# A vision-transformer tower on one core: the order of work on all engines written anew

**Trace summary.** The page is one execution under the profiler, slowest core; times in us unless marked ns, Lnnn a source line. Parts: engine busy times, 40 slices in busy tenths (PEclk is TensorE's granted clock), DMA queues, the critical chain, the costliest instruction groups (busy, mean ns, idle before and its releaser), DMA issues.

```text
span 331.7 us, 9823 instructions
## 1 busy us (share of the span) xinstructions
PE 304.7 (92%) x3902; PEld 231.1 (70%) x3902; DVE 280.6 (85%) x786; ACT 188.9 (57%) x322; POOL 85.3 (26%) x134
## 2 busy tenths in 40 slices
PE   7999999998998988987999989999799997999845
PEld 6787888886776776666657668767476676588324
DVE  3353899999999999999799989989098998599993
ACT  5234931046859456694376863678459455664623
POOL 6221000451123155144331023622113413032000
PEclk9999999999999999999899999999799998999989
DMA  7997035000000000000000000100000000001101
GB/s 277 420 422 287 0 102 184 0 1 3 2 0 0 4 2 2 2 4 4 2 0 2 3 4 0 59 9 3 4 2 2 2 0 5 3 4 65 65 1 63
DMA packets 5612, 16.70 MB, mean 50 GB/s; under 512 B 528, under 2 KB 2752, under 8 KB 5056
## 3 DMA queue, kind: packets, MB, share of 16 engines
q1 hardware_dynamic: 5344, 15.80, 12.6%
q10 hardware_dynamic: 224, 0.29, 0.2%
HBM read 13.99 MB, written 2.10 MB: 48 GB/s over the span
## 4 chain that ended last, share of the span: by engine, by line
DVE 47%; PE 40%; issue 8%; ACT 2%; POOL 1%; DMA 1%; DVEq 0%; SPq 0%; ACTq 0%; POOLq 0%
DVE o L965 17%; PE banks L616 8%; PE banks L624 7%; PE banks L672 6%; DVE stats L860 5%; DVE z L871 4%; PE banks L816 4%; DVE h L856 4%; PE banks L748 3%; PE banks L720 2%; DVE qs L1056 2%; PE banks L826 2%; PE banks L789 2%; DVE gated L1051 2%; PE banks L835 1%
## 5 line engine op out<-in xcount | busy, mean ns | idle before, releaser
L965 DVE SCALAR_TENSOR_TENSOR o<-v,taps,o 128x64 f32<-128x64 f32 (+14 forms) x240 | 73.3, 379 | 0.0
L672 PE MATMUL banks<-wp_sb,xT 128*128 128x256 f32 x192 | 46.1, 397 | 0.8 <-DMA xT<-in_x 0.8
L412 POOL TENSOR_SCALAR ve<-mv 128x2 f32<-128x2 f32 x32 | 7.9, 246 | 134.6 <-DVE mv L863 134.6
L672 PEld LDWEIGHTS banks<-wp_sb,xT 128*128 128x128 f32 x192 | 37.4, 199 | 6.7 <-DMA xT<-in_x 1.5
L624 PE MATMUL banks<-zT,mixer_sb 128*128 128x256 f32 x128 | 30.8, 385 | 0.0
L624 PE MATMUL banks<-zT,attn_sb 128*128 128x256 f32 x128 | 30.4, 384 | 0.0
L421 POOL TENSOR_TENSOR h<-h,by_row_sb 128x512 f32<-128x512 f32 x16 | 20.4, 1276 | 36.6 <-DVE z L871 36.6
L871 DVE TENSOR_SCALAR z<-h,mv,rstd 128x256 f32<-128x256 f32 x64 | 24.7, 430 | 4.4 <-POOL rstd L415 4.2
L624 PEld LDWEIGHTS banks<-zT,attn_sb 128*128 128x128 f32 x128 | 23.6, 190 | 4.5 <-issue 1.0
L508 ACT ACTIVATE hid<-banks,by_part_sb 128x256 f32<-128x256 f32 x64 | 24.9, 485 | 2.5 <-PE banks L708 2.4
L624 PEld LDWEIGHTS banks<-zT,mixer_sb 128*128 128x128 f32 x128 | 23.5, 190 | 3.6 <-issue 0.4
(11 more groups left out here) (152 smaller groups left out, 626.3 us busy)
## 6 DMA issues: line engine op xcount, KB each, us to landing
xT<-in_x SPq DMA_DIRECT2D x7, 768.0 KB, 4.9
out<-h SPq DMA_DIRECT2D x8, 256.0 KB, 2.1
q_blocks<-in_w_gate_up SPq DMA_DIRECT2D x1, 1024.0 KB, 9.0
gated<-in_w_gate_up SPq DMA_DIRECT2D x1, 1024.0 KB, 10.9
attn_sb<-in_attn SPq DMA_DIRECT2D x1, 1024.0 KB, 8.6
att_blocks<-in_w_down SPq DMA_DIRECT2D x1, 1024.0 KB, 8.7
wp_sb<-in_w_patch SPq DMA_DIRECT2D x3, 256.0 KB, 4.4
xT<-in_x SPq DMA_DIRECT2D x3, 256.0 KB, 4.8
```

The source lines that it names most:

```text
L672: ins = pe.matmul(banks.at("patch", c)[:, t * HID:(t + 1) * HID], xT[c % XT_BUFS][:, k, tok(t)], wp_sb[:, k, :], start=(k == 0), stop=(k = ...
L965: link(vec.scalar_tensor_tensor(dst[:, :, lag:], src[:, :, 0:SEQ - lag], tap, dst[:, :, lag:], ALU.mult, ALU.add))
```

**Timings so far.**

- time, median of 3 runs: 334.02 us (333.84 to 334.17)
- profiled execution: own time, span in the trace: 333.65 us, 331.7 us
- TensorE matmul busy: 304.7 us (92%), 3902 instructions
- TensorE weight load busy: 231.1 us (70%), 3902
- VectorE busy: 280.6 us (85%), 786
- ScalarE busy: 188.9 us (57%), 322
- GpSimd busy: 85.3 us (26%), 134
- chain that ended last, by engine: VectorE 47%, TensorE 40%, issue 8%, ScalarE 2%
- granted TensorE clock, mean: 0.979

**Computes.**

```python
h = patches @ W.T + b + pos_emb                      # 768 -> 256
h = h + attn0(layernorm(h))   # u, v = silu(x @ W_uv); u * causal_conv(taps, v) @ W_o, over 16 tokens
h = h + ffn0(layernorm(h))    # (gelu(x @ U1 @ V1 + b1) @ U2) @ V2 + b2, rank 64, inner 1024
h = h + attn1(layernorm(h))   # 16 heads of 16; scores centred, / mean abs, causal, relu ** 4, normalised
h = h + ffn1(layernorm(h))    # ternary weights, 8-bit activations: down(silu(gate(x)) * up(x)), inner 1024
```

**Patch.** All five lists are replaced. The words are the same ones, each once; their order and the bank numbers differ, and no code outside the lists is touched. The new order was computed with a model of the kernel that counts TensorE's instructions in blocks of 256 and when each block arrives. Of the long diff, the parts on the DMA queue, on TensorE (its beginning, a part of the middle, the late part) and on VectorE (its beginning and its end):

```diff
 SP_TEXT = """
-    xload.0 xload.1 lposb.0 lrest.0 lraw.0 xload.2 lmix.0 lattn.0 xload.3 ldown.0 llow.0 lv1.0 xload.4 xload.5
+    xload.0 xload.1 lmix.0 lposb.0 lraw.0 xload.2 lattn.0 xload.3 lv1.0 llow.0 ldown.0 lrest.0 xload.4 xload.5
     xload.6 xload.7 store.0 store.1 store.2 store.3 store.4 store.5 store.6 store.7
 PE_TEXT = """
-    patch.0:0 tturn0.0:1 patchb.0 tmm0.0 patch.1:2 patchb.1 tturn1.0 turn0.0:3 patch.2:4 tmm1.0 u.0:5 turn0.1:6
-    patchb.2 u.1:7 tturn2.0 v.0:0 tmm2.0 v.1:2 tturn3.0 turn0.2:3 wsum.0:5 tmm3.0 patch.3:6 u.2:4 patchb.3
+    patch.0:0 tturn0.0:1 patchb.0 tmm0.0 patch.1:2 patchb.1 tturn1.0 turn0.0:3 patch.2:4 tmm1.0 v.0:5 turn0.1:6
+    u.0:7 tturn2.0 v.1:0 tmm2.0 u.1:2 patchb.2 wsum.0:3 tturn3.0 patch.3:5 tmm3.0 patchb.3 turn0.2:6 patch.4:7
...
-    k.5:5 sumsb.4 g3.2:67 u1.6:0 turn1.7:2 ffa.6:56 u1.7:3 spread.4:01 q.5:2 ffb.6:45 u2.6:7 av.3:23 scores.5:01
-    u2b.6 sumsa.5:6 proj.3:4 sumsb.5 av.4:23 ffa.7:01 proj.4:5 spread.5:23 ffb.7:67 turn3.3:4 u2.7:0 v2.6:1
-    g0.3:56 u2b.7 g1.3:72 t4a.2:3 g2.3:45 v2.7:0 g3.3:71 turn3.4:3 t4b.2:6 vv.5:4 turn2.6:2 g0.4:57 k.6:3
-    g1.4:60 av.5:12 g2.4:45 proj.5:3 t4a.3:6 turn2.7:7 g3.4:12 t4b.3:4 k.7:5 q.6:6 q.7:7 vv.6:1 scores.6:34
-    turn3.5:0 vv.7:2 sumsa.6:5 scores.7:67 g0.5:10 sumsb.6 sumsa.7:3 g1.5:42 t4a.4:1 g2.5:67 spread.6:45 sumsb.7
-    t4b.4:0 g3.5:26 da.2:4 da.3:5 spread.7:23 av.6:67 db.2 proj.6:6 db.3 t4a.5:7 av.7:23 da.4:1 proj.7:4 t4b.5:0
-    da.5:6 db.4 db.5 turn3.6:7 g0.6:23 g1.6:50 g2.6:41 g3.6:76 turn3.7:2 g0.7:53 g1.7:40 g2.7:71 g3.7:26 t4a.6:5
+    g3.2:75 sumsa.3:6 turn2.4:1 wo.6:4 wo.7:2 turn2.5:3 k.4:7 k.5:0 q.4:5 q.5:1 vv.4:3 scores.4:45 vv.5:7
+    sumsb.3 sumsa.4:2 scores.5:01 t4a.2:3 turn1.6:4 spread.3:56 sumsb.4 t4b.2:3 u1.6:4 da.2:5 turn1.7:6
+    spread.4:23 db.2 u1.7:6 av.3:23 ffa.6:45 ffa.7:01 av.4:67 proj.3:2 ffb.6:34 ffb.7:56 sumsa.5:7 u2.6:2
+    sumsb.5 u2b.6 proj.4:3 turn3.3:4 u2.7:0 spread.5:12 u2b.7 g0.3:75 v2.6:6 g1.3:34 av.5:12 g2.3:07 turn3.4:3
+    g3.3:61 v2.7:2 g0.4:50 turn2.6:4 g1.4:36 proj.5:7 g2.4:15 k.6:4 g3.4:23 q.6:0 turn2.7:1 vv.6:5 k.7:4
+    scores.6:23 q.7:6 sumsa.6:0 vv.7:1 t4a.3:4 sumsb.6 t4b.3:7 scores.7:23 turn3.5:6 da.3:5 db.3 sumsa.7:4
+    g0.5:07 spread.6:12 g1.5:63 sumsb.7 g2.5:50 t4a.4:1 g3.5:27 av.6:56 t4b.4:3 spread.7:01 da.4:2 proj.6:4 db.4
+    t4a.5:7 av.7:56 da.5:3 t4b.5:0 proj.7:1 db.5 turn3.6:4 g0.6:72 g1.6:56 g2.6:04 g3.6:13 turn3.7:7 g0.7:50
...
 DVE_TEXT = """
-    tstat2.0 tnorm2.0 embed.2 tcopy2.0 z0.2 tcopy3.0 wmean.0 ttaps.0 conva.0 tb0.0 conva.1 tb1.0 convb.0 convb.1
-    convc.0 convc.1 convd.0 convd.1 gateo.0 gateo.1 embed.3 embed.4 addwo.0 addwo.1 z0.3 z0.4 conva.2 z1.0
+    tstat2.0 tnorm2.0 tcopy2.0 embed.2 wmean.0 tcopy3.0 z0.2 ttaps.0 conva.0 conva.1 convb.0 convb.1 convc.0
+    convc.1 convd.0 convd.1 gateo.0 gateo.1 tb0.0 embed.3 tb1.0 addwo.0 addwo.1 z0.3 z1.0 conva.2 z1.1 convb.2
...
-    fin.2 qn0.5 addproj.6 qn1.5 fin.3 q3.6 addproj.7 fin.4 fin.5 q3.7 m0.6 m1.6 m2.6 m3.6 qmax.6 m0.7 m2.7 m1.7
-    m3.7 qn0.6 qmax.7 qn1.6 qn0.7 qn1.7 fin.6 fin.7
+    mask.6 kpar.7 q3.5 vpar.6 den.6 vpar.7 qn0.4 mask.7 fin.3 qn1.4 smul.6 m0.5 m1.5 m2.5 den.7 m3.5 qmax.5
+    smul.7 qn0.5 addproj.6 qn1.5 fin.4 q3.6 addproj.7 fin.5 q3.7 m0.6 m2.6 m3.6 m1.6 qmax.6 m0.7 m2.7 m1.7 m3.7
+    qn0.6 qmax.7 qn1.6 qn0.7 qn1.7 fin.6 fin.7
```

More of the change, by code:

```diff
@@ L56 @@
 PE_TEXT = """
-    patch.0:0 tturn0.0:1 patchb.0 tmm0.0 patch.1:2 patchb.1 tturn1.0 turn0.0:3 patch.2:4 tmm1.0 u.0:5 turn0.1:6
-    patchb.2 u.1:7 tturn2.0 v.0:0 tmm2.0 v.1:2 tturn3.0 turn0.2:3 wsum.0:5 tmm3.0 patch.3:6 u.2:4 patchb.3
-    patch.4:7 v.2:0 patchb.4 patch.5:2 patchb.5 patch.6:5 wo.0:3 wo.1:1 patchb.6 patch.7:0 turn0.3:4 turn0.4:6
-    patchb.7 u.3:7 turn1.0:3 u.4:1 u1.0:4 turn0.5:6 turn1.1:2 v.3:5 u1.1:7 ffa.0:23 ffa.1:45 ffb.0:67 u.5:0
-    u2.0:2 ffb.1:67 u2b.0 wo.2:3 v.4:1 turn0.6:3 u2.1:4 v2.0:5 u2b.1 turn1.2:2 u.6:6 u1.2:7 v2.1:3 ffa.2:12
@@ L62 @@
[L62 to L66, removed]
@@ L67 @@
-    v.7:7 ffa.4:45 ffa.5:01 ffb.4:23 ffb.5:67 u2.4:4 t4a.0:5 av.2:23 t4b.0:5 u2b.4 proj.2:2 t4a.1:3 v2.4:5
-    t4b.1:0 u2.5:1 scores.3:67 u2b.5 sumsa.3:4 wo.6:3 v2.5:0 sumsb.3 turn2.4:5 da.0:1 da.1:6 k.4:7 spread.3:23
-    db.0 db.1 q.4:5 turn3.2:4 turn2.5:0 vv.4:7 g0.2:23 turn1.6:5 g1.2:41 scores.4:67 wo.7:2 sumsa.4:4 g2.2:31
-    k.5:5 sumsb.4 g3.2:67 u1.6:0 turn1.7:2 ffa.6:56 u1.7:3 spread.4:01 q.5:2 ffb.6:45 u2.6:7 av.3:23 scores.5:01
-    u2b.6 sumsa.5:6 proj.3:4 sumsb.5 av.4:23 ffa.7:01 proj.4:5 spread.5:23 ffb.7:67 turn3.3:4 u2.7:0 v2.6:1
@@ L77 @@
-    da.6:4 t4b.6:7 t4a.7:3 t4b.7:1 db.6 da.7:2 db.7
+    patch.0:0 tturn0.0:1 patchb.0 tmm0.0 patch.1:2 patchb.1 tturn1.0 turn0.0:3 patch.2:4 tmm1.0 v.0:5 turn0.1:6
+    u.0:7 tturn2.0 v.1:0 tmm2.0 u.1:2 patchb.2 wsum.0:3 tturn3.0 patch.3:5 tmm3.0 patchb.3 turn0.2:6 patch.4:7
+    v.2:0 patchb.4 u.2:2 patch.5:4 patchb.5 patch.6:3 wo.0:1 wo.1:6 patchb.6 patch.7:0 turn1.0:2 turn0.3:5
+    patchb.7 u1.0:1 turn1.1:6 v.3:2 u1.1:5 u.3:1 ffa.0:67 ffa.1:45 ffb.0:12 u2.0:6 turn0.4:7 u2b.0 ffb.1:12
+    v.4:7 u2.1:4 v2.0:5 u2b.1 u.4:6 v2.1:1 wo.2:2 wo.3:7 turn2.0:4 turn0.5:6 k.0:5 turn2.1:1 q.0:2 turn1.2:4
@@ new lines @@
+    k.1:6 u1.2:7 q.1:5 scores.0:12 vv.0:4 scores.1:67 sumsa.0:5 turn1.3:1 vv.1:2 u1.3:4 sumsa.1:1 sumsb.0
+    ffa.2:67 sumsb.1 v.5:4 spread.0:23 u.5:5 u2.2:6 ffb.2:23 turn0.6:7 av.0:45 turn0.7:0 wo.4:1 u2b.2
+    spread.1:23 proj.0:4 ffa.3:56 v2.2:7 av.1:01 u2.3:2 proj.1:3 ffb.3:45 turn3.0:6 v.6:0 u2b.3 g0.0:17
+    turn2.2:4 g1.0:53 turn1.4:6 g2.0:02 k.2:1 u1.4:4 q.2:5 turn3.1:6 g3.0:70 v.7:3 g0.1:21 scores.2:45 g1.1:67
+    sumsa.2:3 g2.1:20 v2.3:6 g3.1:45 wo.5:7 sumsb.2 vv.2:2 ffa.4:45 u.6:0 spread.2:67 u.7:3 ffb.4:45 t4a.0:6
@@ new lines @@
+    turn2.3:7 t4b.0:0 u2.4:3 da.0:6 av.2:12 db.0 turn1.5:7 u2b.4 u1.5:0 proj.2:4 ffa.5:12 k.3:5 ffb.5:67 q.3:3
+    v2.4:0 t4a.1:1 u2.5:2 t4b.1:5 u2b.5 da.1:4 turn3.2:6 db.1 g0.2:73 v2.5:1 g1.2:52 vv.3:0 g2.2:64 scores.3:23
+    g3.2:75 sumsa.3:6 turn2.4:1 wo.6:4 wo.7:2 turn2.5:3 k.4:7 k.5:0 q.4:5 q.5:1 vv.4:3 scores.4:45 vv.5:7
+    sumsb.3 sumsa.4:2 scores.5:01 t4a.2:3 turn1.6:4 spread.3:56 sumsb.4 t4b.2:3 u1.6:4 da.2:5 turn1.7:6
+    spread.4:23 db.2 u1.7:6 av.3:23 ffa.6:45 ffa.7:01 av.4:67 proj.3:2 ffb.6:34 ffb.7:56 sumsa.5:7 u2.6:2
@@ L78 @@
+    g1.7:12 g2.7:74 g3.7:36 t4a.6:5 da.6:1 t4b.6:7 t4a.7:3 t4b.7:0 db.6 da.7:4 db.7
 """
 ACT_TEXT = """
[L80 to L88, removed]
@@ L89 @@
-    s2.3 s3.3 xqt.4 gqb.2 zt2.6 s0.4 ke.6 s1.4 yt.5 s2.4 gqa.3 zt2.7 s3.4 gqb.3 ke.7 qe.6 qa.6 qe.7 qa.7 sabs.6
-    xqt.5 sqa.6 sqb.6 sabs.7 s0.5 madq.6 sqa.7 s1.5 sqb.7 s2.5 madq.7 aa.6 s3.5 yt.6 gqa.4 aa.7 gqb.4 gqa.5 yt.7
-    gqb.5 xqt.6 s0.6 s1.6 s2.6 s3.6 xqt.7 s0.7 s1.7 s2.7 s3.7 gqa.6 gqb.6 gqa.7 gqb.7
+    tsilu.0 tdecay.0 tact0.0 wabs0.0 wabs1.0 zt0.0 tact1.0 vs.0 zt0.1 us.0 vs.1 wabs2.0 tact2.0 us.1 ta0.0 ta1.0
+    ta2.0 zt0.2 vs.2 us.2 tern0.0 tern1.0 zt1.0 zt0.3 low.0 zt1.1 vs.3 low.1 tern2.0 us.3 hida.0 hidb.0 zt0.4
@@ new lines @@
+    hida.1 low2.0 hidb.1 vs.4 low2.1 us.4 zt2.0 zt0.5 ke.0 zt2.1 qe.0 zt1.2 qa.0 ke.1 low.2 qe.1 qa.1 sabs.0
+    sqa.0 sabs.1 sqb.0 zt1.3 sqa.1 low.3 sqb.1 madq.0 hida.2 vs.5 madq.1 aa.0 us.5 hidb.2 yt.0 zt0.6 zt0.7
+    low2.2 aa.1 hida.3 yt.1 hidb.3 xqt.0 vs.6 low2.3 s0.0 zt2.2 s1.0 zt1.4 s2.0 ke.2 low.4 qe.2 xqt.1 qa.2 s3.0
+    vs.7 s0.1 sabs.2 s1.1 sqa.2 s2.1 sqb.2 s3.1 madq.2 hida.4 us.6 aa.2 us.7 gqa.0 zt2.3 gqb.0 hidb.4 yt.2 zt1.5
+    low2.4 low.5 hida.5 ke.3 hidb.5 qe.3 qa.3 gqa.1 gqb.1 low2.5 xqt.2 s0.2 s1.2 s2.2 sabs.3 s3.2 sqa.3 zt2.4
@@ new lines @@
+    sqb.3 zt2.5 ke.4 qe.4 qa.4 qe.5 ke.5 qa.5 sabs.4 madq.3 sqa.4 sqb.4 sabs.5 gqa.2 zt1.6 madq.4 gqb.2 aa.3
+    zt1.7 low.6 low.7 aa.4 yt.3 hida.6 sqa.5 sqb.5 yt.4 hidb.6 madq.5 hida.7 low2.6 hidb.7 xqt.3 aa.5 low2.7
+    s0.3 s1.3 yt.5 s2.3 xqt.4 s3.3 s0.4 zt2.6 s1.4 s2.4 ke.6 s3.4 qe.6 zt2.7 qa.6 ke.7 sabs.6 sqa.6 qe.7 sqb.6
+    qa.7 madq.6 gqa.3 gqb.3 xqt.5 sabs.7 sqa.7 s0.5 sqb.7 aa.6 s1.5 s2.5 madq.7 s3.5 gqa.4 yt.6 gqb.4 aa.7 gqa.5
+    yt.7 gqb.5 xqt.6 s0.6 s1.6 s2.6 s3.6 xqt.7 s0.7 s1.7 s2.7 s3.7 gqa.6 gqb.6 gqa.7 gqb.7
@@ L94 @@
     tap0.0 tstat0.0 tnorm0.0 sgn.0 tgamma.0 tcopy0.0 embed.0 tstat1.0 z0.0 tnorm1.0 embed.1 tcopy1.0 z0.1
-    tstat2.0 tnorm2.0 embed.2 tcopy2.0 z0.2 tcopy3.0 wmean.0 ttaps.0 conva.0 tb0.0 conva.1 tb1.0 convb.0 convb.1
-    convc.0 convc.1 convd.0 convd.1 gateo.0 gateo.1 embed.3 embed.4 addwo.0 addwo.1 z0.3 z0.4 conva.2 z1.0
-    embed.5 embed.6 z0.5 tb2.0 z0.6 z1.1 convb.2 embed.7 convc.2 conva.3 convd.2 z0.7 gateo.2 convb.3 addwo.2
-    convc.3 z1.2 convd.3 addv2.0 conva.4 addv2.1 z2.0 gateo.3 convb.4 convc.4 z2.1 convd.4 gateo.4 conva.5
@@ L99 @@
[L99 to L103, removed]
@@ L104 @@
-    z1.7 kpar.5 den.4 m3.2 qmax.2 smul.4 qn0.2 qn1.2 mask.5 addproj.3 den.5 q3.3 addproj.4 smul.5 q3.4 addv2.6
-    m0.3 m1.3 m2.3 z2.6 addv2.7 m3.3 vpar.5 qmax.3 z2.7 m0.4 kpar.6 qn0.3 m2.4 qn1.3 addproj.5 m1.4 m3.4 qmax.4
```

(28 more changed lines are left out.)

**Outcome.** Change in run time: +0.76%.

The new lists make the kernel slower: 335.46 us median of 20 runs (333.02 to 338.21) against 333.93 us (331.32 to 336.93, 20 runs). The ratio is 1.0076, 95% interval 1.0049 to 1.0102, so 0.5 to 1.0% slower. Forecast was 330.6 us, faster. Some executions fall into a slower state: the ratios compare the others alone, the medians are of all.

A forecast was written before the change was run, and what follows sets the result against it. VectorE was taken to bound 80 to 120 us, TensorE with its waits 200 to 240 us. Terms -3.0, -1.4 and +1.0 us sum to -3.4 us, from 334.02 to 330.6 us, 8 in 10 between 325.5 and 335.8.

The forecast's parts named there:

- third term: Whole kernel: new waits from down weights loaded behind lv1 and llow and every chain's new neighbours, estimated at +1.0 us.
- first term: Attention scores on TensorE: half of 6.04 us of mid-operation stops for its own instructions would go, -3.0 us.
- second term: Tail: final additions of chunks 2 to 5 leave the late chain around addproj.6 and addproj.7, about -1.4 us.
- The rival that I had named: Instruction stops move, reordered VectorE work delays last chunks about 2.5 us: 336.5 us; slower by over 0.2% had chance 0.26.

**Why the prediction was wrong.**

The prediction summed -3.0 us (half of TensorE's stops for instructions gone), -1.4 us (final additions out of the tail) and +1.0 us (new waits) to 330.6 us; the kernel took 335.46 us, a ratio of 1.0076 (1.0049 to 1.0102). That is inside the stated range of 325.5 to 335.8 us, but on the slower side, which had a chance of 0.26.

**The main cause is the beginning: VectorE's long full stretch starts later, the first convolution at 38.04 instead of 35.16 us, and what the rest of the new order gains is less than that.** The new TensorE list puts the second half of chunk 2's embedding behind four groups of matmuls, and the last product for the convolution taps behind 2.8 us of embedding matmuls. VectorE's list has chunk 2's embedding ahead of the taps: it stands idle for 6.50 us in a row, and is then busy 39.45 of 40 us from 80 to 120 us. Within their intervals the measured times follow how far VectorE is, at the first convolution and at the first attention mask (one execution of each; masks compare only under the same lists):

| kernel | first convolution, us | first mask, us | ratio to before (interval) |
|---|---|---|---|
| old lists (before) | 35.16 | 127.45 | 1 |
| old lists, new order of loads | 35.14 | 127.02 | 1.0023 (0.9985 to 1.0061) |
| old lists, new beginning | 38.30 | 130.50 | 1.0117 (1.0073 to 1.0162) |
| new lists, old beginning | 34.95 | 111.06 | 0.9948 (0.9912 to 0.9983) |
| new lists, embedding and taps' product moved forward | 35.51 | 112.06 | 1.0001 (0.9969 to 1.0033) |
| new lists, only the embedding moved forward | 38.23 | 112.41 | 1.0064 (1.0032 to 1.0096) |
| new lists (after) | 38.04 | 113.18 | 1.0076 (1.0049 to 1.0102) |

Under the new lists the old beginning takes 335.46 to 332.74 us, 2.7 us less; under the old lists the new beginning takes 333.06 to 335.75 us, 2.7 us more. By the ratios the beginning costs 1.3 and 1.2%, about 4 us, so its price is not known to better than 2.7 to 4 us; the trace's 2.88 us are 0.86% of 334 us. Under the old lists the masks are still 3.05 us late, under the new ones 2.12 us, since there VectorE with an early start has to wait 0.80 us for TensorE behind the convolutions.

VectorE takes the words of its list in order: TensorE started the taps' last product at 36.40 us and needed 0.61 us, but the copy of the taps starts at 37.59 us, when the normalisation of chunk 2 ahead of it in the list is done. That VectorE does not pass over the word ahead is what the Trainium skill says of its queue (TensorE: Matmul & The Clock Gate, section "Architectural detail: the array is 16× 32×32, not 1× 128×128": ScalarE and VectorE are strict FIFO). The trace agrees with its 37.59 us.

**The step that failed is the third term.** "New waits, +1.0 us" was a figure for everything that I had not followed, and of the beginning I had followed only the loads; the beginning alone cost 2.7 us or more. The stretch from 80 to 120 us was rightly read as full, but I did not ask when it starts. The order of loads alone gave 1.0023 (0.9985 to 1.0061), with the convolutions at 35.14 us: no delay there. The matmul that moved stood in the diff, and so did the fact that VectorE's list waits for it ahead of the taps.

**The first term, fewer stops for instructions, had the right mechanism, and little of its gain was left.** TensorE's stops on "issue" from 40 to 300 us fell from 10.4 to 4.7 us, more than the 3.0 us forecast. Other traces bear this out: 11.6 to 12.2 us in three with the old lists behind the beginning, 5.0 to 7.7 us in three with the new. But TensorE's waits for other engines in the same stretch rose from 4.5 to 11.5 us (2.2 us for an attention mask, 1.5 for a ScalarE activation, and others). That the one wait became the other is likely, not shown. Both gain terms together were put at -4.4 us; with the new lists behind the old beginning the kernel gained 0.5% (0.2 to 0.9%), about 1.7 us, and with the new lists and only the embedding and the taps' product moved forward nothing (1.0001).

**The second term, final additions done earlier, shows no gain.** Two of the four final additions did leave the tail, but one that was moved ahead of the last two chunks still stands on the chain that ended last, at 286.98 us: VectorE does the same work earlier. It was also further behind by then: busy 33.24 us of 240 to 280 us (37.30 before), and 18.07 of 20 us from 280 to 300 us (14.45 before). The addition that starts the last two chunks' end began at 298.59 us, before at 298.47 us. No run has this term alone.

**The rival that I had named did not happen as told.** I had priced a late end at 336.5 us through stops that move and last chunks that are delayed in the reordered second half. Some stops did move, from the scores (8.6 to 1.0 us) to attention times values (0.2 to 3.4 us), but in all they shrank. The price was near by luck, the place was wrong: the delay is in the first 38 us.

What stays open: what else of the beginning costs time (the new lists with only the embedding and the taps' product moved forward took 333.44 us, with the whole old beginning 332.74; the intervals of the ratios overlap, but the first mask is 1.00 us later), and what the new loads cost, within -0.15 and +0.61%.

**What to carry to other kernels.**

When all orders change, follow first the one chain that ends where the busiest engine starts its long full stretch: a delay there is paid unless a later wait of that engine takes it up (here 2.1 to 3.1 of some 3.1 us were left 75 to 95 us later), while a gain in the middle must survive every other engine's order. Look for words that an in-order engine waits for ahead of the work that matters, and read from the other engine's list what now stands before them. A list with fixed buffers should be checked for the buffer numbers too: one wrong bank made TensorE wait 5.25 us here.

**What the runs showed of the hardware.**

TensorE can stop in the middle of a group of many small matmuls with nothing released before it goes on: 1.94, 2.21 and 1.89 us in the scores before, while the new order has its longest, 2.1 us, in attention times values. That it waits for instructions is borne out by the DMA queue that the page of the profile calls instruction (31 packets, 0.51 MB in each run):

```profile
q8 instruction: 31, 0.51, 0.6%
```

In the kernel before its packets start at 154.20, 232.91 and 276.42 us, and the three stops end at 156.53, 235.24 and 278.88 us. In the eight traces together, all 25 such stops over 0.8 us between 40 and 300 us end 2.2 to 2.9 us behind the start of a packet. Moving other work around the small matmuls changed where such a stop falls and took away part of it (10.4 to 4.7 us in all).

Behind a stop of nearly the same length, 1.94 and 1.92 us in the same operation, the granted clock of TensorE stood at 0.72 from 155 to 160 us in one execution, between its levels of 1.2 and 2.4 GHz, and at 1.00 in another; VectorE's later work differs by 1.6 us between them from there on (3.04 us apart ahead of it, 1.46 us behind).
